# Layer 3 of an audio tower: exponentials and masks over two chunks at once, the front of a unit in two parts, values through the output weights first

## The diff under test

- Chunks go in pairs: one exponential and one mask of 128x1024 over two banks instead of two of 128x512. TensorE does two sums, then two products that lie four chunks back. `wts` has eight places instead of four.
- The front of a unit is begun one unit earlier: in a unit the kernel makes queries and scores and the 16 best of each half for the unit after the next, and ends the front (candidates, threshold, split, mixes, factor) of the next one. `sc` is held twice. `first_front` also does the first part for the second unit.
- The back: the four transposes of `kvT` are replaced by four matmuls of the values with the output weights. `pe_mix`, its copy `act_mixed` and `mixT` go; `pe_out` multiplies the probabilities with the product. The copy of the values moves from VectorE to ScalarE.
- All steps stand at new places between the pairs.

```diff
@@ -53,7 +53,9 @@
 TABLES = 2
 UNITS = TABLES * GROUPS
 PLACES = 4
-LAG = 3
+PAIRS = CHUNKS // 2
+LAG = 4
+RING = 8
 BANKS = 8
 LOWEST = -3.0e38
...
@@ -1281,7 +1283,9 @@
         m, s = self.m, self.s
         pe.wait_ge(s["weights_split"], k)
         pe.wait_ge(s["input"], k)
-        if k > 1:
+        if m.backs:
+            pe.wait_ge(s["values"], k)
+        elif k > 1:
             pe.wait_ge(s["mixes"], 2 * (k - 1))
         for part in range(2):
...
@@ -1324,15 +1327,17 @@
 
     def pe_sum(self, pe, u, c):
         m, s = self.m, self.s
-        n = u * CHUNKS + c
-        if n >= 4:
-            pe.wait_ge(s["weights"], n - 3)
+        pair = u * PAIRS + c // 2
+        if pair >= 2 and c % 2 == 0:
+            pe.wait_ge(s["weights"], pair - 1)
 
         if u and c in (0, 2 * SELECTORS):
             pe.wait_ge(s["mixes"], 2 * u - 1 + c // (2 * SELECTORS))
         e = c % SELECTORS
-        pe.matmul(m.ps[:, c % 4, :], m.sel[:, e * 128:(e + 1) * 128], m.mixes[:, u % 2, c // SELECTORS, :], start=True,
-                  stop=True).then_inc(s["sum"], 1)
+        ins = pe.matmul(m.ps[:, c % 4, :], m.sel[:, e * 128:(e + 1) * 128], m.mixes[:, u % 2, c // SELECTORS, :], start=True,
+                        stop=True)
+        if c % 2:
+            ins.then_inc(s["sum"], 1)
 
     def pe_product(self, pe, u, c):
         m, s = self.m, self.s
@@ -1340,24 +1345,22 @@
         if u % GROUPS == 0 and c == 0:
             pe.wait_ge(m.table_loaded[table], 16)
             pe.sem_clear(m.table_loaded[table])
-        pe.wait_ge(s["weights"], u * CHUNKS + c + 1)
+        pe.wait_ge(s["weights"], u * PAIRS + c // 2 + 1)
         if u and c == 0:
             pe.wait_ge(s["kv"], u)
-        pe.matmul(m.ps[:, 4 + u % 2, :], m.table[:, table, c * 128:(c + 1) * 128], m.wts[:, (u * CHUNKS + c) % 4, :],
+        pe.matmul(m.ps[:, 4 + u % 2, :], m.table[:, table, c * 128:(c + 1) * 128], m.wts[:, (u * CHUNKS + c) % RING, :],
                   start=c == 0, stop=c == CHUNKS - 1).then_inc(s["product"], 1)
 
-    def pe_attention_scores(self, pe, k, q):
+    def pe_attention_scores(self, pe, k, q, other):
         m, s = self.m, self.s
         pe.wait_ge(s["kv"], k)
-        if m.fronts:
-            pe.wait_ge(s["scores"], k)
-            if k > 1:
-                pe.wait_ge(s["factor_copied"], k - 1)
+        if k > 1:
+            pe.wait_ge(s["mixes"], 2 * (k - 1))
+            pe.wait_ge(s["factor_copied"], k - 1)
+            pe.wait_ge(s["output_weights"], 16 * (k - 1))
         for b in range(GS):
             at = slice(b * T, (b + 1) * T)
-            pe.transpose(m.ps[:, 6, at], m.kvT[:, at], m.w["ident"])
-        for b in range(GS):
-            at = slice(b * T, (b + 1) * T)
+            pe.matmul(m.ps[:, 6, b * F:(b + 1) * F], m.kvT[0:F, at], m.wo[:, other, :], start=True, stop=True)
             last = pe.matmul(m.ps[:, 7, at], m.queries[F:128, q, at], m.kvT[F:128, at], start=True, stop=True)
         last.then_inc(s["kv_turned"], 1)
 
@@ -1369,21 +1372,12 @@
             last = pe.transpose(m.ps[:, 7, at], m.probs3[:, at], m.w["ident"])
         last.then_inc(s["probs_turned"], 1)
 
-    def pe_mix(self, pe, k):
+    def pe_out(self, pe, k):
         m, s = self.m, self.s
         pe.wait_ge(s["probs_copied"], k)
-        for b in range(GS):
-            at = slice(b * T, (b + 1) * T)
-            last = pe.matmul(m.ps[0:F, 7, at], m.vals[:, b, :], m.probsT[:, at], start=True, stop=True)
-        last.then_inc(s["mixed"], 1)
-
-    def pe_out(self, pe, k, q):
-        m, s = self.m, self.s
-        pe.wait_ge(s["mixed_copied"], k)
-        if k > 1:
-            pe.wait_ge(s["output_weights"], 16 * (k - 1))
-        for b in range(GS):
-            last = pe.matmul(m.ps[:, 7, b * F:(b + 1) * F], m.mixT[:, b * T:(b + 1) * T], m.wo[:, q, :],
+        pe.wait_ge(s["values"], k)
+        for b in range(GS):
+            last = pe.matmul(m.ps[:, 7, b * F:(b + 1) * F], m.probsT[:, b * T:(b + 1) * T], m.vals[:, b, :],
                              start=True, stop=True)
         last.then_inc(s["out"], 1)
 
@@ -1394,10 +1388,15 @@
         a.wait_ge(s["query_in_psum"], k)
         a.activation(m.queries[:, place, :], m.ps[:, 6, :], ACT.Copy, scale=1.0 / WSCALE).then_inc(s["query"], 1)
 
-    def act_scores(self, a, k):
+    def act_scores(self, a, k, q):
         m, s = self.m, self.s
         a.wait_ge(s["scores_in_psum"], k)
-        a.copy(m.sc[:], m.ps[:, 6, :]).then_inc(s["scores"], 1)
+        a.copy(m.sc[:, q, :], m.ps[:, 6, :]).then_inc(s["scores"], 1)
+
+    def act_values(self, a, k):
+        m, s = self.m, self.s
+        a.wait_ge(s["kv_turned"], k)
+        a.copy(m.vals[:].rearrange("p b f -> p (b f)"), m.ps[:, 6, 0:GS * F]).then_inc(s["values"], 1)
 
     def act_exp16(self, a, k):
         m, s = self.m, self.s
@@ -1416,18 +1415,20 @@
         a.wait_ge(s["factor_spread"], k)
         a.copy(m.factorT[:, q, :], m.ps[:, 7, :]).then_inc(s["factor_copied"], 1)
 
-    def act_exp(self, a, u, c):
-        m, s = self.m, self.s
-        n = u * CHUNKS + c
-        a.wait_ge(s["sum"], n + 1)
-        if n >= 4:
-            a.wait_ge(s["weights"], n - 3)
-        a.activation(m.exps[:, n % 4, :], m.ps[:, c % 4, :], ACT.Exp, bias=m.shift[:, 0:1]).then_inc(s["exp"], 1)
-
-    def act_attention(self, a, k):
+    def act_exp(self, a, u, p):
+        m, s = self.m, self.s
+        pair = u * PAIRS + p
+        a.wait_ge(s["sum"], pair + 1)
+        if pair >= 2:
+            a.wait_ge(s["weights"], pair - 1)
+        at = slice(2 * (p % 2), 2 * (p % 2) + 2)
+        a.activation(m.exps[:, at, :].rearrange("p k t -> p (k t)"), m.ps[:, at, :].rearrange("p k t -> p (k t)"), ACT.Exp,
+                     bias=m.shift[:, 0:1]).then_inc(s["exp"], 1)
+
+    def act_attention(self, a, k, half):
         m, s = self.m, self.s
         a.wait_ge(s["attn_max"], k)
-        for b in range(GS):
+        for b in range(2 * half, 2 * half + 2):
             at = slice(b * T, (b + 1) * T)
             a.activation(m.probs3[:, at], m.msk[:, at], ACT.Exp, bias=m.amax[:, b:b + 1], scale=F ** -0.5,
...
@@ -1463,30 +1459,32 @@
         ins.then_inc(self.s["dve"], 1)
         v.wait_ge(self.s["dve"], self.links)
 
-    def dve_weights(self, v, u, c):
-        m, s = self.m, self.s
-        n = u * CHUNKS + c
-        v.wait_ge(s["exp"], n + 1)
-        if n >= 4:
-            v.wait_ge(s["product"], n - 3)
-        v.scalar_tensor_tensor(m.wts[:, n % 4, :], m.ps[:, c % 4, :], 0.0, m.exps[:, n % 4, :], ALU.is_ge,
+    def dve_weights(self, v, u, p):
+        m, s = self.m, self.s
+        pair = u * PAIRS + p
+        v.wait_ge(s["exp"], pair + 1)
+        if 2 * pair >= RING:
+            v.wait_ge(s["product"], 2 * pair - RING + 2)
+        flat = lambda ap: ap.rearrange("p k t -> p (k t)")
+        sums, at = slice(2 * (p % 2), 2 * (p % 2) + 2), slice(2 * pair % RING, 2 * pair % RING + 2)
+        v.scalar_tensor_tensor(flat(m.wts[:, at, :]), flat(m.ps[:, sums, :]), 0.0, flat(m.exps[:, sums, :]), ALU.is_ge,
                                ALU.mult).then_inc(s["weights"], 1)
 
-    def scores_by_half(self):
-        return self.m.sc[:].rearrange("p (i k) -> p i k", k=KEYS)
-
-    def dve_first8(self, v, k, half):
...
                                           ALU.subtract)
         self.link(v, last)
 
+    def dve_mixes(self, v):
+        m, s = self.m, self.s
         v.tensor_copy(m.split16[:, 2:4, :, 0:KEYS], m.split16[:, 0:2, :, 0:KEYS])
         v.tensor_copy(m.split16[:, 2, :, KEYS:2 * KEYS], m.split16[:, 1, :, KEYS:2 * KEYS])
         v.tensor_copy(m.split16[:, 3, :, KEYS:2 * KEYS], m.split16[:, 0, :, KEYS:2 * KEYS]).then_inc(s["scores_split"], 1)
...
@@ -1569,10 +1569,9 @@
             v.wait_ge(s["factor_copied"], k - 1)
         v.tensor_tensor(m.kvT[:], m.ps[:, 4 + q, :], m.factorT[:, q, :], ALU.mult).then_inc(s["kv"], 1)
 
-    def dve_values(self, v, k):
+    def dve_masked(self, v, k):
         m, s = self.m, self.s
         v.wait_ge(s["kv_turned"], k)
-        v.tensor_copy(m.vals[:], m.ps[:, 6, :].rearrange("p (b c) -> p b c", b=GS)[:, :, 0:F]).then_inc(s["values"], 1)
         v.tensor_tensor(m.msk[:].rearrange("p (b t) -> p b t", b=GS), m.ps[:, 7, :].rearrange("p (b t) -> p b t", b=GS),
                         spread(m.w["causal"], 1, GS), ALU.add).then_inc(s["masked"], 1)
 
...
@@ -1617,15 +1619,19 @@
             lay.pe_turn_mixes(pe, 1, 0)
             lay.pe_spread_factor(pe, 1)
             lay.pe_turn_mixes(pe, 1, 1)
+            lay.pe_queries(pe, 2)
+            lay.pe_scores(pe, 2, 1)
 
         @block.scalar
         def _(a):
             lay.act_queries(a, 1, 0)
-            lay.act_scores(a, 1)
+            lay.act_scores(a, 1, 0)
             lay.act_exp16(a, 1)
             lay.act_mixes(a, 1, 0, 0)
             lay.act_factor(a, 1, 0)
             lay.act_mixes(a, 1, 0, 1)
+            lay.act_queries(a, 2, 1)
+            lay.act_scores(a, 2, 1)
 
         @block.vector
         def _(v):
...
```

(211 more changed lines are left out.)

3 lines of the change are left out of this document (1 added, 2 removed).

## What the kernel has to compute

```python
q = (x @ Wq).reshape(b, n, HEADS, DIM) * DIM ** (-0.5)
kv_scores, indices = _pk(x, Wq_pk, pk_keys)      # 16 best of 64 + 64 product keys, then 16 best sums, softmax
ind = indices + offsets[None, None, :, None]
k = jnp.einsum('bnhk,bnhkd->bnhd', kv_scores, keys_table[ind])
v = jnp.einsum('bnhk,bnhkd->bnhd', kv_scores, values_table[ind])
sim = jnp.einsum('bihd,bjhd->bhij', q, k)
sim = jnp.where(causal, sim, neg)
attn = jax.nn.softmax(sim, axis=-1)
out = jnp.einsum('bhij,bjhd->bhid', attn, v)
out = out.transpose(0, 2, 1, 3).reshape(b, n, HEADS * DIM)
return out @ Wo
```

## Where the time went without the edit

| what | before |
|---|---|
| median of 3 executions | 5174.52 us (5170.11 to 5182.03) |
| the profiled execution: its own time, its span | 5173.25 us, 5171.5 us |
| busy share of the span: TensorE, VectorE, ScalarE | 83%, 67%, 45% |
| from 4000 to 4500 us: busy TensorE, VectorE, ScalarE | 484.68, 381.14, 302.51 us, granted clock 0.99 |
| from 2400 to 5160 us: steps of `dve_out` (one in each unit) | 62 |
| one ScalarE copy of 128x1024 f16 (`act_mixes`), of 128x512 f32 (`act_factor`) | 1004 ns, 577 ns |
| TensorE: the 8 instructions of `pe_mix` (3609.43 us), of `pe_spread_factor` (3624.72 us) | 1.09 us, 1.05 us |
| TensorE: 4 transposes of f32 (`pe_turn_probs`, 3604.52 us) | 0.60 us |

### Profiler output for the unedited kernel

The page is one execution under the profiler, slowest core; times in us unless marked ns, Lnnn a source line. Parts: engine busy times, 40 slices in busy tenths (PEclk is TensorE's granted clock), DMA queues, the critical chain, the costliest instruction groups (busy, mean ns, idle before and its releaser), DMA issues. The chain is left out here.

```text
span 5171.5 us, 59210 instructions
## 1 busy us (share of the span) xinstructions
PE 4273.3 (83%) x18682; PEld 2329.8 (45%) x18682; DVE 3488.1 (67%) x9953; ACT 2344.6 (45%) x4468; POOL 121.2 (2%) x264
## 2 busy tenths in 40 slices
PE   2666767675767685749999999999999999999998
PEld 1444444444444443424444444444444444444444
DVE  4655556564647464647777777777777777777776
ACT  2313131413131313226666656666566666566665
POOL 0000000000000000000000000000000000000000
PEclk9676768685858585869999999999999999999999
DMA  3000000000000000000000000000000000000000
GB/s 100 1 6 1 6 1 6 1 6 0 6 0 6 1 6 1 6 22 21 4 4 20 3 21 4 4 21 4 5 20 4 4 20 3 21 4 4 20 4 10
DMA packets 23235, 52.12 MB, mean 10 GB/s; under 512 B 10864, under 2 KB 19184, under 8 KB 20464
## 3 DMA queue, kind: packets, MB, share of 16 engines
q1 hardware_dynamic: 22496, 45.34, 2.9%
q10 hardware_dynamic: 400, 2.62, 0.2%
HBM read 46.91 MB, written 1.05 MB: 9 GB/s over the span
## 5 line engine op out<-in xcount | busy, mean ns | idle before, releaser
L1346 PE MATMUL ps<-wts,table 128*128 128x512 f32 x4096 | 2119.9, 600 | 23.7 <-DVE wts L1472 21.3
L1472 DVE SCALAR_TENSOR_TENSOR wts<-ps,exps 128x512 f32<-128x512 f32 x2048 | 1399.5, 690 | 646.4 <-ACT exps L1425 439.3
L1425 ACT ACTIVATE exps<-ps,shift 128x512 f32<-128x512 f32 x2048 | 1373.6, 685 | 959.5 <-PE ps L1334 958.4
L1346 PEld LDWEIGHTS ps<-wts,table 128*128 128x128 f32 x4096 | 755.5, 191 | 658.7 <-DVE wts L1472 300.6
L1334 PE MATMUL ps<-mixes,sel 128*128 128x512 f16 x2048 | 780.8, 382 | 15.8 <-issue 13.6
L874 PE MATMUL ps<-path,tree_w 128*128 128x512 f16 x2040 | 481.8, 390 | 17.6 <-DVE path L1031 16.8
L1334 PEld LDWEIGHTS ps<-mixes,sel 128*128 128x128 f16 x2048 | 200.3, 98 | 407.9 <-issue 298.5
L261 ACT ACTIVATE std<-var 128x4 f32<-128x4 f32 x80 | 16.4, 205 | 709.1 <-DVE var L251 709.1
L1034 DVE TENSOR_TENSOR path<-path,turn 128x2048 f16<-128x2048 f16 (+2 forms) x264 | 301.5, 1180 | 46.4 <-DVE path L1034 25.8
L874 PEld LDWEIGHTS ps<-path,tree_w 128*128 128x128 f16 x2040 | 200.8, 101 | 242.4 <-DVE path L1031 19.8
L274 PE MATMUL ps<-packed,n 128*64 128x128 f32 x640 | 78.5, 425 | 163.7 <-DVE n L255 104.5
(11 more groups left out here) (257 smaller groups left out, 5264.6 us busy)
## 6 DMA issues: line engine op xcount, KB each, us to landing
table<-table_dram SPq DMA_DIRECT2D x9, 2048.0 KB, 7.7
front<-head_dram SPq DMA_DIRECT2D x65, 128.0 KB, 2.1
path<-win_dram SPq DMA_DIRECT2D x9, 640.0 KB, 3.9
path<-tree_w_dram SPq DMA_DIRECT2D x11, 512.0 KB, 14.8
path<-tree_w_dram ACTq DMA_DIRECT2D x5, 512.0 KB, 20.9
path<-wide_dram SPq DMA_DIRECT2D x1, 1920.0 KB, 11.2
packed<-pack_dram SPq DMA_DIRECT2D x1, 1902.0 KB, 20.8
wo<-head_dram SPq DMA_DIRECT2D x64, 16.0 KB, 2.0
```

The source lines that it names most:

```text
L1346: pe.matmul(m.ps[:, 4 + u % 2, :], m.table[:, table, c * 128:(c + 1) * 128], m.wts[:, (u * CHUNKS + c) % 4, :], start=c == 0, stop=c == CH ...
L1425: a.activation(m.exps[:, n % 4, :], m.ps[:, c % 4, :], ACT.Exp, bias=m.shift[:, 0:1]).then_inc(s["exp"], 1)
L1472: v.scalar_tensor_tensor(m.wts[:, n % 4, :], m.ps[:, c % 4, :], 0.0, m.exps[:, n % 4, :], ALU.is_ge, ALU.mult).then_inc(s["weights"], 1)
```

## Forecast, written ahead of the run

TensorE was taken as the bound; 0.6 us matmul time plus 1.5 us waits in each of 64 units gave 134 us, less 8 us longer start: 5174.5 - 126 = 5048 us, 8 in 10 between 5005 and 5100 us.

## Measured

Change in run time: -4.6%.

The changed kernel takes 4936.35 us (median of 4 executions, 4934.15 to 4938.58) against 5173.2 us before (4 executions): a ratio of 0.954, 95% interval 0.953 to 0.955. That is 237 us less, and outside the range of the prediction on the fast side. The profiled execution has a span of 4934.2 us.

A forecast was written before the change was run, and what follows sets the result against it.

The forecast's parts named there:

- TensorE is the bound, and its list sets the end: From 4000 to 4500 us TensorE is busy 484.68 of 500 us, and its instruction order sets the end.
- A chunk costs 1.07 us, and side steps of VectorE stretch it: On TensorE a chunk without waits takes 1.07 us, or 1.50 us where VectorE puts a side step between two masks.
- Matmul time, 0.6 us a unit: TensorE saves four transposes (0.45 us) and a block (about 1.1 us), less a new 1.1 us block: about 0.6 us.
- Waits, 1.5 of 2.4 us would go: Of 2.4 us a unit that TensorE waits for masks, 1.5 us would go.
- the heaviest stretch: In pairs 5 to 8 VectorE has about 9.8 us of work and TensorE about 10.1 us.
- some left at the new seams: Part of the 2.4 us of mask waits a unit would stay at new seams; 1.5 us would go.
- Wide instructions: A pair's mask takes 1.22 us against 1.38 on VectorE, its exponential 1.1 against 1.37 on ScalarE; neither is on the path alone.
- The longer start, 8 us: Queries, scores and 16 best of a second unit before the loop give back about 8 us.
- The rival: Coarser pair loop delays masks 0.4 us in each of eight pairs, 3.2 us a unit: about 5195 us; chance of slower 0.05.

## Afterwards

### Why the prediction was wrong in size and right in direction

**The main cause.** A unit, of which the layer has 64, got 3.88 us shorter, 44.13 to 40.25 us. 2.02 us of this are waits of TensorE for VectorE. They vanished because VectorE's steps for the front of a unit now lie over two units instead of all between chunks 6 and 23 of one. With the front put back in one piece at well chosen places, the places of the other steps on all three engines moved to suit it, and pairs, wide instructions, deeper buffer and new back kept, a unit took 42.45 instead of 40.25 us and the kernel 5069 us instead of 4936 us. Whether the spread would have been enough without pairs and the deeper buffer was not run. Another 1.81 us are matmul time, read from the distances between matmuls: four transposes (0.42 us) and the block that mixed the values (1.10 us) are gone, the last block of the back costs 0.84 instead of 1.13 us, and the new block of the output weights costs nothing. When the attention scores beside it were moved to the same half of TensorE's rows, a unit took 0.89 us more and the kernel 5000.3 us.

**TensorE is the bound, and its list sets the end: right.** It was busy 97% of the stretch from 4000 to 4500 us before and 99% after, and the distances between its matmuls add up to the length of a unit in both.

**A chunk costs 1.07 us, and side steps of VectorE stretch it: right.** A pair without a block or a wait costs 2.15 us. The waits before add up to 2.02 us where the prediction had 2.4: it took 44.5 us for a unit, a mean that held changes of round, where a steady one took 44.13.

**Matmul time, 0.6 us a unit: the step that failed most.** The prediction counted about 1.1 us for the new block of the output weights, from the length of a block of the same shape. The duration of an instruction block was taken for its price. The new matmuls use partitions 0 to 63 and those issued in turn with them 64 to 127, and the kernel after has both blocks in 1.19 us, one alone being 1.18. The last block of the back gained 0.29 us where about 0.15 was left for its new shape; why was not tested. The true term is 1.81 us, 1.2 us more a unit or 77 us in 64 units, which is most of the 112 us between the 5048 us forecast and the 4936 us measured. The Trainium skill, "TensorE: Matmul & The Clock Gate", section "Part 3: Packing small matmuls — row/col tiling", states that matmuls in different row groups run concurrently; the runs here agree, with 1.98 us for the block on one half against 1.10 us on two. Of the order of matmuls the same page of the Trainium skill, "Part 2: What happens when you issue a matmul", states that only weight loads are pulled ahead and that the matmuls themselves "stay in program order". The trace of the kernel with the two blocks one after the other differs in its recorded starts: matmuls of the second block start from 0.50 us on, before three of the first.

**Waits, 1.5 of 2.4 us would go: too careful.** All 2.02 us went. The prediction's own sum for the heaviest stretch, 9.8 us of VectorE work against 10.1 us of TensorE in pairs 5 to 8, with over a microsecond of slack, said that none should stay, and the trace after has 9.5 us against 10.2; "some left at the new seams" had no row behind it. This term was 0.5 us a unit too small, some 33 us.

**Wide instructions: sizes right, and worth nothing here.** A pair's mask took 1.22 us and its exponential 1.11 us, as estimated, and as the prediction held neither is on the path by itself. With 128x512 instructions put back alone the kernel took 4938.96 us, within 3 us of the changed one.

**The longer start, 8 us: right in size, but not the whole loss.** It was 9.0 us. The sum left out that each change of round now costs more, 7.4 us over three of them. What remains, about 5 us at both ends of the kernel, went the other way and was not taken apart.

**The rival: masks delayed beyond their slack because a loop over pairs is coarser, 0.4 us in each of eight pairs, and a slower kernel: did not occur.** The trace after has no wait for a mask in a steady unit.

### What to carry to other kernels

Where one engine is the bound and waits for another that has time to spare on average, look at how the other's side work lies along the loop. Here an even spread of the same work was worth about 2 us in 42, and with the work spread, masks that took 11% less time were worth nothing.

Before a matmul block with a contraction over half the rows is given a price, see which partitions it and its neighbours use: in turn on different halves a second block was free, one after the other it cost 0.50 us, on the same half 0.89 us.

### What the runs showed of the hardware

Matmuls on different halves of the rows overlapped even when written as two separate blocks of eight instructions, and their recorded starts then did not follow the order of the program (the first of the second block at 3646.72 us, the last of the first at 3647.05 us).

In the kernel with the front in one piece at its first places, a wait of TensorE of 2.13 us was followed by 4 us at a mean granted clock of 0.57 to 0.58, which cost 1.7 us more; a wait of 2.12 us one unit later was followed by 1.00, though TensorE had been busy 1.89 of the last 4 us ahead of both. A wait's price can thus be nearly double its length, and a kernel can change between two lengths of unit, 43.47 and 45.17 us, mostly in turn, with every instruction the same. What decides whether the clock falls is not shown.
